# Token moments of the normalised rows: ScalarE sums in place of VectorE bn_stats

## The edit

ScalarE computes, for each chunk and part, the sum (Identity) and the sum of squares (Square) by two instructions with a summed output; the main output goes to a scratch area. It does so at the end of each step, two moments per step until step 45 and three from step 46, and the rest after the last step; part 3 joins the list at step 53, part 4 after the loop. VectorE then adds the five partial sums of each moment and divides by 2048. The bn_stats, bn_aggr and the two instructions that made the second moment of mean and variance are gone.

```diff
+            def moment(m, c, k, q):
+                lo = PART[q - 1] + 1 if q else 0
+                b = (lo // 4) * 4096 + c * 512 + (lo % 4) * 128
+                n = (PART[q] + 1 - lo) * 128
+                a.wait_ge(x2t_ev, PART[q] + 1)
+                if m >= 2:
+                    a.wait_ge(mst_ac, m - 1)
+                a.activation(junk[:, (m % 2) * 512:(m % 2) * 512 + n], xt[:, b:b + n], (AF.Identity, AF.Square)[k], bias=0.0,
+                             scale=1.0, accum_out=mstat[:, c * 10 + k * 5 + q:c * 10 + k * 5 + q + 1]
+                             ).then_inc(mst_ac, 1)
...
+                lt, odd = divmod(g - S_X2T - 1, 2)
+                if 0 <= lt and odd == 0 and lt in PART:
+                    pending.extend((c, k, PART.index(lt)) for c in range(C) for k in range(2))
+                for c, k, q in pending[:2 if g < 46 else 3]:
+                    moment(n_mom, c, k, q)
+                    n_mom += 1
+                del pending[:2 if g < 46 else 3]
+
+            pending.extend((c, k, len(PART) - 1) for c in range(C) for k in range(2))
+            for c, k, q in pending:
+                moment(n_mom, c, k, q)
+                n_mom += 1
             a.wait_ge(v_bd, 3)
...
-                    if lt in PART:
-                        pending.extend((c, PART.index(lt)) for c in range(C))
-                n = len(pending) if g == NSTEP - 1 else 4 if g >= NSTEP - 3 else 1
-                for c, q in pending[:n]:
-                    lo = PART[q - 1] + 1 if q else 0
-                    b = (lo // 4) * 4096 + c * 512 + (lo % 4) * 128
-                    v.wait_ge(x2t_ev, PART[q] + 1)
-                    v.bn_stats(mstat[:, c * 30 + q * 6:c * 30 + q * 6 + 6],
-                               xt[:, b:b + (PART[q] + 1 - lo) * 128]).then_inc(mst_bn, 1)
-                del pending[:n]
...
-            v.wait_ge(mst_bn, 40)
-            for c in range(C):
-                x = v.bn_aggr(mcols[:, c * 2:c * 2 + 2], mstat[:, c * 30:c * 30 + 30])
-            x.then_inc(m_ch, 1)
+            v.wait_ge(mst_ac, 80)
+            v.tensor_reduce(mcols, mstat[:, 0:80].rearrange("p (x q) -> p x q", q=5), AX.X,
+                            ALU.add).then_inc(m_ch, 1)
             m3 = mcols.rearrange("p (c k) -> p c k", c=C)
             v.wait_ge(m_ch, 1)
-            v.tensor_mul(mtmp[:, 0:8], m3[:, :, 0], m3[:, :, 0]).then_inc(m_ch, 1)
-            v.wait_ge(m_ch, 2)
-            v.tensor_add(m3[:, :, 1], m3[:, :, 1], mtmp[:, 0:8]).then_inc(m_ch, 1)
+            v.tensor_scalar(mcols, mcols, 1.0 / 2048.0, None, ALU.mult).then_inc(m_ch, 2)
```

More of the change, by code:

```diff
@@ L149, in build_program @@
         mtmp = yt.bitcast(F32)[:, Y_MTMP:Y_MTMP + 64]
+        junk = w3[:, W3_WD:W3_WD + 1024]
         bb = w3.bitcast(F32)[64:65, W3_BB:W3_BB + 1024]
@@ L221, in build_program @@
         o_ap = sem("o_ap")
+        mst_ac = sem("mst_ac")
         v_eps = sem("v_eps")
@@ L242, in build_program @@
         x2t_ev = sem("x2t_ev")
-        mst_bn = sem("mst_bn")
         m_ch = sem("m_ch")
@@ L601, in _ @@
             a.wait_ge(v_eps, 1)
+            def moment(m, c, k, q):
[8 more added lines that the diff above has]
+                             ).then_inc(mst_ac, 1)
+            pending = []
+            n_mom = 0
             for g in range(NSTEP):
@@ L764, in half_aside @@
                              ).then_inc(st_ad, 1)
-            pending = []
             for g in range(NSTEP):
```

## The computation

```python
x = _layernorm(x + attn(x))              # attn: q, k, v, features, softmaxes, Wo
base = einsum('btd,od->bto', x, base_W) + base_b
m1 = x.mean(axis=1)                      # over the tokens
m2 = (x * x).mean(axis=1)
inv_var = 1.0 / (disc_sigma * disc_sigma)
losses = (einsum('bd,ed->eb', m2, inv_var) - 2.0 * einsum('bd,ed->eb', m1, disc_mu * inv_var)
          + sum(disc_mu * disc_mu * inv_var, axis=1)[:, None]) / D
idx = argmin(losses, axis=0)
h = relu(einsum('btd,bdr->btr', x, down_W[idx]) + down_b[idx])
a = einsum('btr,brd->btd', h, up_W[idx]) + up_b[idx]
y = einsum('btd,bod->bto', a, conv_W[idx])          # + conv_b[idx]
out = _layernorm(x + base + y)
```

## Baseline

| what | value |
|---|---|
| time, median of 3 runs (lowest to highest) | 447.03 us (446.56 to 449.76) |
| the profiled execution's own time | 447.7 us |
| its span on the slowest core (all cores 441.7 to 446.2) | 446.2 us |
| PE busy | 387.9 us, 87% of the span |
| DVE busy | 231.0 us, 52% |
| ACT busy | 194.3 us, 44% |
| POOL busy | 61.5 us, 14% |
| chain that ended last: PE, DVE, ACT | 71%, 13%, 3% |
| ACT and DVE busy in 290 to 310 us | 14.92 and 15.60 us of 20 |
| ACT and DVE busy in 330 to 350 us | 6.05 and 17.27 us of 20 |

### One profiled run, no edit

The page is one execution under the profiler, slowest core; times in us unless marked ns, Lnnn a source line. Parts: engine busy times, 40 slices in busy tenths (PEclk is TensorE's granted clock), DMA queues, the critical chain, the costliest instruction groups (busy, mean ns, idle before and its releaser), DMA issues.

```text
span 446.2 us, 6671 instructions; the slowest of 8 cores (441.7 to 446.2 us)
## 1 busy us (share of the span) xinstructions
PE 387.9 (87%) x2117; PEld 182.5 (41%) x2117; DVE 231.0 (52%) x461; ACT 194.3 (44%) x351; POOL 61.5 (14%) x72
## 2 busy tenths in 40 slices
PE   0599999989999989999999999999888789866670
PEld 0155555535444455544444444444343334322220
DVE  0046777740100284323455567777888840377664
ACT  1045555521111143387575666676432101165554
POOL 8400000000000020033332232333100050000000
PEclk9999999989999999999999999999999699988866
DMA  7999999999800000000000000000000049033433
GB/s 92 164 166 172 155 168 183 168 166 174 143 1 1 1 6 2 1 0 1 1 1 1 0 1 1 1 1 1 1 0 2 0 62 172 3 142 154 165 154 142
DMA packets 9427, 30.92 MB, mean 69 GB/s; under 512 B 1425, under 2 KB 2065, under 8 KB 8498
## 3 DMA queue, kind: packets, MB, share of 16 engines
q0 software_dynamic: 6368, 21.90, 30.9%
q1 hardware_dynamic: 3026, 8.61, 4.9%
HBM read 44.01 MB, written 8.39 MB: 117 GB/s over the span
## 4 chain that ended last, share of the span: by engine, by line
PE 71%; DVE 13%; issue 6%; DMA 4%; ACT 3%; POOL 1%; DVEq 1%; ACTq 0%; POOLq 0%
PE pb L349 13%; PE pb L430 13%; PE pb L321 13%; PE pb L454 11%; PE pb L409 6%; DMA w<-wk 3%; DVE lnst L900 3%; PE pb L497 2%; DVE lnst L901 2%; PE pb L506 2%; PE pb L485 2%; PE pb L335 2%; PE pb L442 2%; PE pb L337 2%; PE pb L533 2%
## 5 line engine op out<-in xcount | busy, mean ns | idle before, releaser
L321 PE MATMUL pb<-xt,w 128*128 128x512 bf16 x256 | 65.1, 398 | 16.0 <-DMA xt<-xT 14.3
L409 PE MATMUL pb<-w,xt 128*128 128x512 bf16 x256 | 68.2, 422 | 12.3 <-ACT yt L668 12.0
L454 PE MATMUL pb<-gt,ekr 128*128 128x512 bf16 x256 | 60.5, 379 | 3.0 <-DVE yt L783 3.0
L430 PE MATMUL pb<-xt,w 128*128 128x512 bf16 x256 | 60.5, 380 | 0.0
L349 PE MATMUL pb<-ekr,xr 128*128 128x512 bf16 x256 | 57.6, 387 | 0.9 <-ACT ekr L588 0.9
L953 POOL TENSOR_TENSOR ekr<-ekr,kring 128x512 bf16<-128x512 bf16 x32 | 36.9, 1152 | 111.0 <-ACT kring L627 111.0
L409 PEld LDWEIGHTS pb<-w,xt 128*128 128x128 bf16 x256 | 26.6, 106 | 49.4 <-issue 25.7
L583 ACT ACTIVATE kring<-pb,smallsb 128x512 bf16<-128x512 f32 x32 | 22.0, 687 | 51.7 <-PE pb L321 51.7
L321 PEld LDWEIGHTS pb<-xt,w 128*128 128x128 bf16 x256 | 24.0, 100 | 43.0 <-issue 22.2
L797 DVE TENSOR_REDUCE mx<-pb 128x8 f32<-128x512 f32 x32 | 22.0, 688 | 37.6 <-PE pb L442 37.6
L349 PEld LDWEIGHTS pb<-ekr,xr 128*128 128x128 bf16 x256 | 25.4, 100 | 31.7 <-issue 3.3
(11 more groups left out here) (139 smaller groups left out, 464.2 us busy)
## 6 DMA issues: line engine op xcount, KB each, us to landing
out<-yt SPq DMA_DIRECT2D x16, 512.0 KB, 2.7
xr<-xtok POOLq DMA_DIRECT2D x4, 1024.0 KB, 53.8
xt<-xT POOLq DMA_DIRECT2D x3, 1024.0 KB, 32.8
w<-wk POOLq DMA_DIRECT2D x8, 256.0 KB, 17.7
w<-wv POOLq DMA_DIRECT2D x1, 2048.0 KB, 74.9
w<-wo POOLq DMA_DIRECT2D x1, 2048.0 KB, 86.3
w<-wq POOLq DMA_DIRECT2D x1, 2048.0 KB, 97.8
w<-wbase POOLq DMA_DIRECT2D x1, 2048.0 KB, 31.0
```

The source lines that it names most:

```text
L321: mm = t.matmul(pb[i % 2][:, 0:512], w1[:, c * 1024 + kc * 128:c * 1024 + kc * 128 + 128], xt[:, ltb * 4096 + kc * 512:ltb * 4096 + kc * 5 ...
L409: mm = t.matmul(bank[:, 0:512], x2t(lt, kc), w1[:, wb:wb + 512], start=(kc == 0), stop=(alone and kc == C - 1))
L430: mm = t.matmul(pb[n % 2][:, 0:512], w2[:, wb:wb + 128], xt[:, xb:xb + 512], start=(kc == 0), stop=(kc == C - 1))
L454: mm = t.matmul(pb[5 + half][:, 0:512], phi((lt // 4) * 8 + c)[:, (lt % 4) * 128: (lt % 4) * 128 + 128], gt[:, c * 1024 + half * 512:c * 1 ...
```

## A guess before measuring

TensorE, with ScalarE and VectorE keeping pace, bounds about 200 to 342 us, then one dependent thread to 364 us. Sum: 447 + 5 + 2 - 2 + 8 = 460 us, range 451 to 471.

## Timing with the edit

The kernel now needs 1.2% more time.

| what | before | after |
|---|---|---|
| median time | 447.66 us (446.56 to 449.76, 4 runs) | 453.32 us (452.78 to 454.47, 4 runs) |
| span of core 3 in the profiled execution | 446.2 us | 450.1 us |

The four runs of the kernel before are the three of the page before and one more. The ratio is 1.0124, with a 95% interval of 1.0079 to 1.017: the change made the kernel slower by 5.66 us, where 13 us had been forecast.

A forecast was written before the change was run, and what follows sets the result against it.

The forecast's parts named there:

- The tail: Behind the last apply (348.25 us): 26 to 32 moments, 13 to 14 us; loss to about 364 us, +8 us.
- The middle: Steps before the last apply: +5 us for some five middle pairs, +2 and -2 us for the later pairs.
- five pairs of steps: Middle stretch: four moments want about 2.8 us against 1.77 us ScalarE idle, each pair grows about 1.0 us: +5.
- forecast +2: Later pairs: three moments per step fall between row statistics and the apply that the transposes wait for, about +2 us.
- forecast -2: Later pairs: VectorE's bn_stats, 0.68 us a pair on the chain, gone over four or five pairs: -2 us.
- The clock: TensorE's wait for the loss: granted clock falls and costs the time; 449 to 451 us with 28 matmuls; no chance given.

## Afterwards

### Why the prediction was half right

**The main cause.** The kernel is slower because the moments of the last two parts, which can only be taken when the last rows are transposed, became 32 ScalarE passes in a row behind the last apply. On core 3 they ran from 344.77 to 357.80 us, 13.0 us, and the loss matmul, on which the choice of the expert, the gather and the hidden layer hang, came 14.59 us after the last transposes instead of 8.03. With these two parts alone put back on VectorE the kernel took 446.65 us, ratio 0.9986 (0.9966 to 1.0006) to the kernel before; with only these two parts on ScalarE it took 453.69 us, ratio 1.0162 (1.0098 to 1.0226). All on ScalarE it is 453.32 us, against 447.66 us before. The forecast was 460 us, 13 us slower: the direction came out by the mechanism foreseen, the size did not.

**The tail: foreseen, about in size.** The forecast was 13 to 14 us for 26 to 32 moments behind the last apply (its prices give 13.6 us for 32, and only 10.6 for 26; there were 32, and they took 13.0), and +8 us for the loss and everything behind it. Counted from the last transposes to the end, +7.3 was measured on that core (6.56 to the loss, 0.75 behind it). The estimates of 0.5 and 0.35 us per moment were near: 384 columns took 507 ns, 128 took 294 ns, and the read of 188 ns behind each lay half under its own pass and half under the next, so that passes followed each other at 0.51 and 0.29 us. The formula of the Trainium skill, "ScalarE: Activation LUTs", section "What ACT_TABLE_LOAD costs", is 186 ns + 0.833 ns per column for constant scale and bias; worked out from it, the estimate is 506 ns for 384 columns and 293 ns for 128, and the trace agrees.

**The middle: the step that failed.** The prediction let each of five pairs of steps grow by about 1.0 us (+5), because four moments were priced at 2.8 us against 1.77 us of idle time, and set another +2 against -2 for the later ones, in all +5. The trace of core 3 shows -2.64 between the transposes near 265 us and the last transposes: the sign of the term is wrong. On this core the forecast +13 stands against +4.7, and 7.6 us of that difference lie here, 0.7 in the tail. It has three parts, by the starts of the transposes in the two traces:

- The five pairs from 282 to 319 us grew by 0.16, 0.43, 0.45, 0.57 and 0.26 us, 1.87 in all. Four moments start 0.61 us apart, 2.4 us in sum, not 2.8, and the 1.77 us in which ScalarE had idled per pair took most of them. The term was of the right kind and over twice too large, 5 for 1.87.
- The next four pairs became shorter by 0.59, 0.79, 0.60 and 0.14 us. Four to six moments want 2.4 to 3.7 us, and ScalarE had idled 2.77 + 1.39 = 4.16 us a pair there. So the forecast +2 for moments in the way of the apply did not come, and the forecast -2 for VectorE's bn_stats leaving the chain did (-2.12).
- The interval from the next-to-last to the last transposes fell from 7.04 to 4.65 us, -2.39. In the old kernel four bn_stats (2.19 us) stood in VectorE's queue ahead of the small instruction that releases the last apply, and it started 2.14 us after ScalarE's row statistics (344.36 to 346.50); without them it started 0.30 us after (342.60 to 342.90), which is 1.84 of the 2.39 us. The prediction put nothing for this: it took the last apply at 348.25 us as fixed, where removing the work also frees the start of the tail.

The kernels with the parts divided between the engines bear this out on core 3. With the first three parts back on VectorE these nine pairs took what they had taken before, to 0.02 us; with the first three parts alone on ScalarE they took what they took in the changed kernel, to 0.02 us, and the stretch up to the last transposes was 1.36 us shorter than before, its last interval 5.92 us with four shorter bn_stats again ahead of the release. So the middle is no loss even by itself: in that kernel the span of the median core, averaged over the runs, was 441.9 us against 444.0 before, though at 0.9986 the gain of the slowest core is not clear of its interval.

**The clock: a rival that fell as the main cause.** TensorE idled 7.11 us ahead of the loss, and the granted clock, which has the levels 1.2 and 2.4 GHz, was on average 0.62 and 0.70 of the upper one in the two stretches of 5 us from 355 us. With 28 unused matmuls in that wait the granted clock was 1.00 there, and the time, 454.61 us, was no better. The Trainium skill, "TensorE: Matmul & The Clock Gate", section "What's actually happening", says that the hardware sets this clock by how busy TensorE has been; both traces agree. The clock was not free on most cores, though, and the prediction had no term for it: with the added matmuls the median core took, in the traced execution, 24.37 us from the loss to the merged expert matrix instead of 25.76, and the median core's span, averaged over the runs, was 447.7 us instead of 449.5 (444.0 before). The slowest core hides this, because in each of these runs one core ended 1.0 to 4.6 us behind the next; in the traced one its gathered weights came late, and why is open.

### What to carry to other kernels

Work that moves to an engine with idle time is cheap where it can be spread over that idle time and dear where its input comes last: price the part behind the last input by itself, and leave it where it takes least time (here 16 bn_stats on VectorE instead of 32 passes on ScalarE). Look also at what the old work was holding up in its engine's in-order queue; here that gave back most of 2.39 us in one place, where the whole change cost 5.66. What a stall costs through TensorE's clock is read on every core, not on one: on core 3 the slower products fitted into the wait for the gather, and the median core still lost 1.4 us.

### What the runs showed that was not expected

- A summed output is an instruction of its own: 80 reads of the accumulator, 188 ns each, 15.0 us of ScalarE's busy time; between passes that follow each other it cost only their overlap of some 0.09 us: a pass of 294 ns started 0.29 us before the next, where of two passes without it one of 0.81 us started 0.72 us before the next.
- ScalarE was busy 19.14 us of the 20 from 290 us on, 14.92 before, and TensorE still 19.08, 20.00 before: filling the idle time of the second engine almost to the brim went with 5% less work of the first one in that stretch.
- In the trace after, TensorE waited 1.18 us for a Relu of ScalarE inside the hidden layer on core 3; the kernel before shows no such wait. It is most of the +1.37 us between the hidden layer and the merged expert matrix. With the 28 unused matmuls, which kept the clock up, no core shows it, and this interval is 17.37 us on seven of eight cores, as before the change. So the wait went with the lowered clock; by what path is open.
